# First norm on ScalarE, values of four tiles by column halves, loads issued as tiles are normed

## The edit

The norm of the first stage is applied by ScalarE, as an activation with scale `rstd` and bias `-mean * rstd`; VectorE makes `-mean`, ScalarE the product. Values are made in units of one tile and one column half, in the order `V_ORDER`: half 0 of tiles 0 to 3, half 1 of tiles 0 to 3, then both halves of each tile from 4 on. A unit has one of four banks. TensorE begins them in step 3 and not 4, and the projection of q and k follows tile 4 s + 4 in its own step, its rotation one step later and not two. x tiles from 4 on and the constants are issued one by one behind the norms of tiles 0 to 3. The ones in `va` are written by four tiles at a time, behind each group's q and k, and not all at the start.

```diff
--- before.py
+++ after.py
@@ -241,7 +241,7 @@
...
-        lnv = SB("lnv", [128, 2], F32); rstd = SB("rstd", [128, 2], F32)
+        nmean = SB("nmean", [128, 2], F32); nmr = SB("nmr", [128, 2], F32); lnv = SB("lnv", [128, 2], F32); rstd = SB("rstd", [128, 2], F32)
...
@@ -360,19 +360,30 @@
         def sp_ln1(e):
             sp_x_tile(e, 0)
             e.dma_start(mats, dconst["mats"]).then_inc(*idl.up("idb", by=16))
-            for t in (1, 2, 3, 4):
+            for t in (1, 2, 3):
                 sp_x_tile(e, t)
+
+            e.wait_ge(*h_rdy.at(0))
+            sp_x_tile(e, 4)
+            e.dma_start(par, dw["par"]).then_inc(*cst.up("par", by=16))
+            e.wait_ge(*h_rdy.at(1))
             e.dma_start(b_rep, dw["bv_rep"]).then_inc(*bvr.up("bv", by=16))
+            e.wait_ge(*h_rdy.at(2))
             sp_x_tile(e, 5)
-            e.dma_start(par, dw["par"]).then_inc(*cst.up("par", by=16))
+            e.dma_start(cosO, dconst["cosO"]).then_inc(*cst.up("cos", by=16))
+            e.wait_ge(*h_rdy.at(3))
             sp_x_tile(e, 6)
-            e.dma_start(cosO, dconst["cosO"]).then_inc(*cst.up("cos", by=16))
             e.dma_start(sinO, dconst["sinO"]).then_inc(*cst.up("sin", by=16))
             sp_x_tile(e, 7)
             e.dma_start(matsf, dconst["matsf"]).then_inc(*cst.up("matsf", by=16))
             e.dma_start(qks, dw["qks_rep"]).then_inc(*cst.up("all", by=16))
             for t in range(8, NT):
                 sp_x_tile(e, t)
+
+
+        V_ORDER = ([(t, 0) for t in range(4)] + [(t, 1) for t in range(4)]
+                   + [(t, h) for t in range(4, NT) for h in range(2)])
+        V_STEP = {th: n for n, th in enumerate(V_ORDER)}

         def dve_row_stats(e, ph, t, src):

@@ -383,6 +394,10 @@
                            src[:, i * 512:(i + 1) * 512]).then_inc(*bst.up(ph, t, i))
             e.wait_ge(*bst.at(ph, t, 1))
             e.bn_aggr(bnm[:, t % 2, :], bns[:, t % 2, :]).then_inc(*bst.up(ph, t))
+            if ph == 0:
+                e.wait_ge(*bst.at(ph, t))
+                e.tensor_scalar(nmean[:, t % 2:t % 2 + 1], bnm[:, t % 2, 0:1], -1.0, None, ALU.mult,
+                                ALU.bypass).then_inc(*bst.up(ph, t, "neg"))

         def act_row_rstd(e, ph, t):
             e.wait_ge(*bst.at(ph, t))
@@ -396,41 +411,32 @@
             e.memset(eps5, 1e-5).then_inc(*ini.up("eps5"))
             e.memset(eps18, 1e-18).then_inc(*ini.up("eps18"))
             e.memset(ln125, float(np.log(0.125))).then_inc(*ini.up("ln125"))
-            for t in range(NT + 7):
+            for t in range(NT + 5):
                 if t < NT:
                     e.wait_ge(*x_ld[t % 8].at(t))
                     dve_row_stats(e, 0, t, XS[t % 8])
-                if 1 <= t <= NT:
-                    dve_ln1_apply(e, t - 1)
-
-                s, r = divmod(t - 7, 4)
-                if t >= 10 and r == 3:
-                    for j in (2 * s, 2 * s + 1):
+
+                s, r = divmod(t - 6, 4)
+                for j in (2 * s, 2 * s + 1):
+                    if r == 0 and 0 <= s < 4:
+                        dve_qk_raw(e, 0, j)
+                    elif r == 1 and 0 <= s < 4:
+                        dve_qk_sin(e, 0, j)
+                    elif r == 2 and 0 <= s < 4:
                         dve_qk_max(e, 0, j)
-                if 6 <= t < NT + 6:
-                    if t == 6:
+                if 5 <= t < NT + 5:
+                    if t == 5:
                         e.wait_ge(*bvr.at("bv"))
-                    dve_v_evict(e, t - 6)
-                if 7 <= t and s < 4:
-                    for j in (2 * s, 2 * s + 1):
-                        if r == 0:
-                            dve_qk_raw(e, 0, j)
-                        elif r == 1:
-                            dve_qk_sin(e, 0, j)
+                    dve_v_evict(e, 2 * t - 10)
+                    dve_v_evict(e, 2 * t - 9)
             dve_bound(e, 0)

-        def dve_ln1_apply(e, t):
-            e.wait_ge(*rrs.at(0, t))
-            if t >= 2:
-                e.wait_ge(*h_tp.at(t - 2))
-            e.tensor_scalar(h1[t % 2], XS[t % 8], bnm[:, t % 2, 0:1], rstd[:, t % 2:t % 2 + 1],
-                            ALU.subtract, ALU.mult).then_inc(*h_rdy.up(t))
-
-        def dve_v_evict(e, t):
-            for h in range(2):
-                e.wait_ge(*v_mm.at(t, h))
-                pairs = lambda a: a[:, h * 512:(h + 1) * 512].rearrange("p (a d) -> p a d", a=8)
-                e.tensor_tensor(va[:, t, :, 2 * h, :], pairs(SC[t % 2]), pairs(b_rep), ALU.add).then_inc(*v_ev.up(t, h))
+        def dve_v_evict(e, n):
+            t, h = V_ORDER[n]
+            e.wait_ge(*v_mm.at(n))
+            pairs = lambda a: a.rearrange("p (a d) -> p a d", a=8)
+            e.tensor_tensor(va[:, t, :, 2 * h, :], pairs(BANK[n % 4]), pairs(b_rep[:, h * 512:(h + 1) * 512]),
+                            ALU.add).then_inc(*v_ev.up(n))

         def act_ln1(e):

@@ -440,6 +446,16 @@
             for t in range(NT + 1):
                 if t < NT:
                     act_row_rstd(e, 0, t)
+                    i = t % 2
+                    e.wait_ge(*bst.at(0, t, "neg"))
+                    e.wait_ge(*rrs.at(0, t))
+                    e.activation(nmr[:, i:i + 1], rstd[:, i:i + 1], AF.Identity,
+                                 scale=nmean[:, i:i + 1]).then_inc(*rrs.up(0, t, "mean"))
+                    e.wait_ge(*rrs.at(0, t, "mean"))
+                    if t >= 2:
+                        e.wait_ge(*h_tp.at(t - 2))
+                    e.activation(h1[i], XS[t % 8], AF.Identity, bias=nmr[:, i:i + 1],
+                                 scale=rstd[:, i:i + 1]).then_inc(*h_rdy.up(t))
                 if t >= 1:
                     e.wait_ge(*h_tp.at(t - 1))
                     e.copy(hT[:, :, (t - 1) * 128:t * 128],
@@ -455,7 +471,6 @@
                                 dw["wv_r"][c:c + 2, :, h * 512:(h + 1) * 512].rearrange("c p n -> p c n")
                                 ).then_inc(*wv_ld[4 * h + c // 2].up("wv", by=16))
             pool_wqk(e, 0)
-            e.memset(va[:, :, :, 1, :], 1.0).then_inc(*vones.up("ones"))
             for s in range(4):
                 for j in (2 * s, 2 * s + 1):
                     pool_qk_square(e, 0, j)
@@ -464,29 +479,33 @@
                         pool_wqk(e, g)
                 for j in (2 * s, 2 * s + 1):
                     pool_qk_sum(e, 0, j)
+                for t in range(4 * s, 4 * s + 4):
+                    e.memset(va[:, t, :, 1, :], 1.0).then_inc(*vones.up(t))
+            vones.up("ones", by=0)
             for c in range(DC):
                 if c == 0:
-                    e.wait_ge(*v_mm.at(NT - 1, 1))
+                    e.wait_ge(*v_mm.at(2 * NT - 1))
                 e.dma_start(wvo[:, c, :], dw["wo_r"][c]).then_inc(*wo_ld.up(c, by=16))

-        def pe_v(e, t):
-            for h in range(2):
-                if t >= 2:
-                    e.wait_ge(*v_ev.at(t - 2, h))
-                for c in range(DC):
-                    if t == 0 and c % 2 == 0:
-                        e.wait_ge(*wv_ld[4 * h + c // 2].at("wv"))
-                    i = e.matmul(SC[t % 2][:, h * 512:(h + 1) * 512], HT(c, t * 128, 128),
-                                 wvo[:, c, h * 512:(h + 1) * 512], start=c == 0, stop=c == 7)
-                i.then_inc(*v_mm.up(t, h))
+        def pe_v(e, n):
+            t, h = V_ORDER[n]
+            e.wait_ge(*hT_ev.at(t))
+            if n >= 4:
+                e.wait_ge(*v_ev.at(n - 4))
+            for c in range(DC):
+                if t == 0 and c % 2 == 0:
+                    e.wait_ge(*wv_ld[4 * h + c // 2].at("wv"))
+                i = e.matmul(BANK[n % 4], HT(c, t * 128, 128), wvo[:, c, h * 512:(h + 1) * 512],
+                             start=c == 0, stop=c == 7)
+            i.then_inc(*v_mm.up(n))

         def pe_ln1(e):
             e.wait_ge(*idl.at("idb"))
-            for t in range(NT + 6):
-
-                s, r = divmod(t - 5, 4)
-                if t >= 9 and r == 0:
-                    for j in (2 * s - 2, 2 * s - 1):
+            for t in range(NT + 4):
+
+                s, r = divmod(t - 4, 4)
+                if r == 3 and s >= 0:
+                    for j in (2 * s, 2 * s + 1):
                         pe_qk_norm(e, 0, j)
                 if t < NT:
                     e.wait_ge(*h_rdy.at(t))
@@ -496,14 +515,14 @@
                         i = e.transpose(TP1[t % 2][:, c * 128:(c + 1) * 128],
                                         h1[t % 2][:, c * 128:(c + 1) * 128], idb)
                     i.then_inc(*h_tp.up(t))
-                if 4 <= t < NT + 4:
-                    e.wait_ge(*hT_ev.at(t - 4))
-                    pe_v(e, t - 4)
-                if t >= 5 and s < 4:
+                if 3 <= t < NT + 3:
+                    pe_v(e, 2 * t - 6)
+                    pe_v(e, 2 * t - 5)
+                if 0 <= s < 4:
                     for j in (2 * s, 2 * s + 1):
                         if r == 0:
```

(5 more changed lines are left out.)

## What the kernel has to compute

```python
def _layernorm(x, axis=-1, eps=1e-5):
    m = jnp.mean(x, axis=axis, keepdims=True)
    v = jnp.var(x, axis=axis, keepdims=True)
    return (x - m) / jnp.sqrt(v + eps)

def _L0_attn_ref(hidden_states, Wq, bq, Wk, bk, Wv, bv, Wo, bo):   # 16 heads of 64
    ...
    q = heads(hidden_states @ Wq + bq)
    k = heads(hidden_states @ Wk + bk)
    v = heads(hidden_states @ Wv + bv)
    ...
    q = _apply_3d_rope(q, f_ids, h_ids, w_ids, d_dim)
    k = _apply_3d_rope(k, f_ids, h_ids, w_ids, d_dim)
    attn = jnp.einsum('bhqd,bhkd->bhqk', q, k) * scale
    attn = jax.nn.softmax(attn.astype(jnp.float32), axis=-1).astype(q.dtype)
    ctx = jnp.einsum('bhqk,bhkd->bhqd', attn, v)
    ctx = ctx.transpose(0, 2, 1, 3).reshape(B, N, D)
    return ctx @ Wo + bo

# x: (8, 2048, 1024); one sequence of (2048, 1024) for each core
x = x + _L0_attn_ref(_layernorm(x, axis=-1), ...)
x = x + _L0_ffn_ref(_layernorm(x, axis=-1), ...)   # two layers of local attention and a gated MLP
```

## Baseline

| | before |
|---|---|
| time, median of 3 runs | 2481.31 us (2475.65 to 2489.61) |
| the profiled execution, its own time | 2479.38 us |
| span of its slowest core (core 3) | 2477.2 us |
| spans of all cores | 2457.4 to 2477.2 us |
| mean granted TensorE clock of the cores | 0.951 to 0.955 |
| busy over the span: PE / DVE / ACT / POOL | 87% / 40% / 48% / 32% |
| busy from 0 to 20 us: PE / DVE / ACT / POOL | 2.02 / 11.62 / 4.19 / 14.11 us |
| busy from 20 to 44.6 us: PE / DVE / ACT / POOL | 9.48 / 8.44 / 5.43 / 0.00 us |
| first exponential of the outer attention | 141.25 us |

### Profiler output for the unedited kernel

One profiled execution on the slowest core, in us unless ns is written; L12 is line 12 of the kernel. 1 busy time (PEld: TensorE's weight loads), 2 busy tenths in 40 slices (PEclk: granted clock), 3 DMA queues, 4 the chain that ended last, 5 costly groups with the idle time before them and its releaser, 6 DMA issues.

```text
span 2477.2 us, 32022 instructions; the slowest of 8 cores (2457.4 to 2477.2 us)
## 1 busy us (share of the span) xinstructions
PE 2158.2 (87%) x9936; PEld 863.2 (35%) x9936; DVE 985.2 (40%) x1431; ACT 1180.3 (48%) x1461; POOL 781.6 (32%) x991
## 2 busy tenths in 40 slices
PE   4899999999988777776999999997778699999995
PEld 2422222222223432222444444442223244444443
DVE  4644444444415646656212222125665422222213
ACT  2169999999994226664231111014666333111100
POOL 2232222222204536566112511225555511321100
PEclk9899999999999889888999999999988799999996
DMA  8120000000015400020643465420002344445437
GB/s 212 26 44 9 10 1 9 10 1 1 16 54 111 157 5 13 5 39 1 98 61 54 71 101 77 95 42 9 9 5 39 55 69 65 77 75 77 82 60 246
DMA packets 59359, 135.73 MB, mean 55 GB/s; under 512 B 6464, under 2 KB 11072, under 8 KB 59200
## 3 DMA queue, kind: packets, MB, share of 16 engines
q0 software_dynamic: 45376, 84.95, 22.6%
q1 hardware_dynamic: 13824, 48.75, 6.1%
HBM read 201.83 MB, written 16.78 MB: 88 GB/s over the span
## 4 chain that ended last, share of the span: by engine, by line
PE 67%; ACT 10%; DMA 7%; issue 7%; DVE 5%; POOL 3%; DVEq 0%; SPq 0%; ACTq 0%; POOLq 0%
PE SC L1471 22%; PE CX L1543 6%; PE FL L1543 6%; PE CX L656 6%; PE SC L642 5%; ACT E L695 5%; PE FL L542 4%; PE FL L974 3%; PE SC L479 2%; PE CX L1147 2%; DMA x1s<-xt 2%; PE SC L938 2%; DMA wvo<-wv_r 2%; ACT Ei L1122 1%; PE SC L1111 1%
## 5 line engine op out<-in xcount | busy, mean ns | idle before, releaser
L1471 PE MATMUL SC<-hn,w 128*128 128x512 bf16 x2752 | 615.5, 386 | 47.5 <-ACT hn L1384 16.2
L695 ACT ACTIVATE E<-SC,negB 128x1024 bf16<-128x1024 f32 x512 | 538.8, 1118 | 24.1 <-PE SC L642 21.2
L1471 PEld LDWEIGHTS SC<-hn,w 128*128 128x128 bf16 x2752 | 272.0, 99 | 390.2 <-issue 78.2
L1485 ACT ACTIVATE gg<-SC,params 128x512 bf16<-128x512 f32 x168 | 115.2, 687 | 445.7 <-PE SC L1471 445.6
L1507 DVE SCALAR_TENSOR_TENSOR h<-SC,params,gg 128x512 bf16<-128x512 f32 (+1 forms) x176 | 131.9, 750 | 489.6 <-ACT gg L1485 480.4
L656 PE MATMUL CX<-E,va 128*128 128x512 bf16 x1024 | 304.2, 381 | 1.2 <-DVE CB L731 0.9
L642 PE MATMUL SC<-qT,kT 64*128 64x512 bf16 x1024 | 201.0, 386 | 39.0 <-ACT E L695 31.9
L1122 ACT ACTIVATE Ei<-SC,negBi 128x1024 bf16<-128x1024 f32 x144 | 154.0, 1083 | 68.1 <-PE SC L1111 67.6
L542 PE MATMUL FL<-hT,wqk 128*128 128x512 bf16 x512 | 178.9, 386 | 0.0
L578 POOL TENSOR_TENSOR sq<-qraw 128x512 bf16<-128x512 bf16 x64 | 66.5, 1038 | 350.1 <-DVE qraw L553 350.1
L1441 POOL DMA_DIRECT2D w<-w1g_t x84 | 44.8, 533 | 375.1 <-PE SC L1471 373.6
(11 more groups left out here) (142 smaller groups left out, 2578.6 us busy)
## 6 DMA issues: line engine op xcount, KB each, us to landing
w<-w_t POOLq DMA_DIRECT2D x64, 352.0 KB, 5.8
w<-w1a_t POOLq DMA_DIRECT2D x84, 256.0 KB, 4.9
w<-w1g_t POOLq DMA_DIRECT2D x84, 256.0 KB, 4.0
ctxT<-x SPq DMA_DIRECT2D x16, 512.0 KB, 18.3
xt<-x SPq DMA_DIRECT2D x16, 512.0 KB, 4.7
x1s<-xt SPq DMA_DIRECT2D x16, 512.0 KB, 5.5
xr<-x1s SPq DMA_DIRECT2D x16, 512.0 KB, 5.8
out<-xr SPq DMA_DIRECT2D x16, 512.0 KB, 6.6
```

Of the source, the lines that this page charges most:

```text
L695: e.activation(E[n % 4], SC[n % 2], AF.Exp, bias=negB[:, g % 2:g % 2 + 1], scale=0.125).then_inc(*ex.up(g, n))
L1471: m = e.matmul(ps, w1[slot][:, c * 128:(c + 1) * 128], hn[:, c, hf * 512:(hf + 1) * 512], start=c == 0, stop=c == 7)
L1485: e.activation(gg[hf], SC[1][:, hf * 512:(hf + 1) * 512], AF.Gelu, bias=b1g_sb[:, l, u:u + 1]).then_inc(*f_gl.up(l, ms, u, hf))
```

## Measured

The edit saved 0.60% of the run time.

| | before | after |
|---|---|---|
| time, median of 22 runs each | 2481.61 us | 2466.14 us |
| ratio after / before, 95% interval | | 0.9940 (0.9927 to 0.9953) |
| the profiled execution, its own time | 2479.38 us | 2460.86 us |
| span of its slowest core (core 3 in both) | 2477.2 us | 2459.3 us |
| spans, mean of the 8 cores | 2467.0 us | 2452.1 us |

The change is 15.5 us faster by the medians. The ratio leaves out disturbed runs, in which the cores of a die showed a lower clock; by the ratio the gain is 14.9 us (11.7 to 18.1).

What follows compares the result with a forecast made beforehand. The prediction took TensorE in the first stage to be bound by weights, then by VectorE's order of work. Start 4.5, gaps 12.6, low clock -2 and tail 1 summed to 16 us, so 2465 us, range 2454 to 2476.

Steps and rivals of the forecast that it cites:

- The gaps: First stage, 63 to 74 and 90 to 101 us: TensorE's waits for VectorE's norm and slow matmuls go, together 12.6 us.
- The start: Up to the first q and k projection: weights there at 45 to 48 us, projection's end about 50, 4 to 5 us saved.
- a low clock: At the first projection: the long wait ahead of it leaves the clock low once, 2 us given back.
- The tail: After the last values, before attention's first exponential: shrinks by 1 us at best.
- The late memsets: On GpSimd in the first stage: they fit into its idle time; no size given.
- the sum: Whole first stage: 4.5 + 12.6 - 2 + 1 = 16 us, all coming off the end.
- The rival: First stage: ScalarE's longer chain and the halves' evictions leave two more gaps, 12.6 us, 2494 us; chance of slower 0.05.

## Review

### Why the prediction was right

It forecast 2465 us, in a range of 2454 to 2476, for the changed kernel; it takes 2466.14 us against 2481.61 before, 15.5 us less.

**The main cause** of the gain is that TensorE no longer waits for VectorE to apply the first norm. In program order VectorE did so behind the sine product, which waited for TensorE's rotation, so on core 3 TensorE stood still twice for 4.0 us, its granted clock fell to 0.50, and the 16 matmuls behind each gap took 5.7 to 5.8 us instead of 3.45. From the end of the first projection to the first exponential, on the mean of the cores, the stage took 86.1 us before and takes 71.8 now: 14.3 of the 18.0 us that it gained. With the norm alone moved to ScalarE, in the kernel before, that stretch takes 74.8 us (11.3 less), the waits shrink from 8.1 us to 2.1, attention starts 10.2 us sooner, and the ratio is 0.9955 (0.9940 to 0.9970), about 11 us of the whole change's 15. With the whole change TensorE is busy in all 66 us behind its first projection, on core 3.

The rest of the change isn't small, and the two overlap. With all of it but the norm on ScalarE, the same stretch takes 80.4 us (5.7 less), the projection ends 4.8 us sooner, attention starts 10.5 us sooner, and the ratio is 0.9965 (0.9952 to 0.9978), about 9 us. Put as terms:

- **The gaps.** The forecast gave 12.6 us for the two gaps, 4.0 of wait and 2.3 of slow matmuls each. The stretch from the first projection's end to the last values takes 13.6 us less on core 3: the mechanism is right, the size a little low. It left out the eight transposes behind each gap, which took 1.01 us instead of 0.61. The forecast named three things that would remove the gaps: the norm on ScalarE, statistics two tiles nearer, evictions a tile later. The first removes the long gaps by itself; two waits of 1.1 us for ScalarE's norm remain. The others, together with the rest of the change and the norm back on VectorE, remove the long gaps too but leave eight waits of up to 1.2 us, 7.5 us together; three of these, 3.5 us, stand behind norms that GpSimd's late memsets had slowed. Statistics and evictions weren't tried apart. And the evictions aren't later by a tile: before and after they come two steps behind their matmuls, and only stand behind VectorE's work on q and k in a step, no longer ahead of it.
- **The start.** The forecast said that the early values would end in a wait for the weights of q and k, and they do: TensorE waited 14.9 us. It put the weights at 45 to 48 us and the projection's end at about 50, 4.5 us sooner, and took off 2 us for a low clock. 45 to 48 us and the 3.45 us of a projection at full clock make 48.5 to 51.5, with 50 in the middle, so the 2 us were a term of their own, and together the two gave 2.5 us. The projection began at 45.4 us, took 5.27 us, 1.8 more than 3.45, and ended at 50.6: 4.0 us sooner. So the clock was priced well, and the start was mis-sized by 1.3 us, since the weights of q came at the early end of the range.
- **What moved the weights.** With all loads issued at once, the later weight lands 43.3 us after its issue instead of 40.6, and the projection starts 3.2 us later and ends as late as in the kernel before; with whole tiles instead of halves the stage loses 1.6 us. The Trainium skill, "DMA: Bandwidth & Descriptors", section "SWDGE vs HWDGE vs iDMA", says that each DMA engine goes round-robin between the queues of the two kinds of issue; by that, x tiles issued by SyncE slow the weights issued by GpSimd. The traces agree in direction: the later weight lands 43.3, 40.6 and 37.9 us after its issue, the longer the x tiles are held back. But with the same held-back loads and the ones of the value tiles written at the start it landed 2.8 us later on the mean of the cores (43.2 against 40.4), so the size isn't firm. One reading was too narrow: that this one weight sets the start. Loaded ahead of the second value halves it let the projection start at 31.5 us, and attention started 0.5 us sooner, no more, as the last value weights then landed at 50.3 us. The bound is the last of the first stage's weights, whichever it is.
- **The tail** shrank by 1.2 us, where 1 was forecast. The late memsets cost nothing that could be seen, with the norm on ScalarE; with the norm on VectorE they slow three of the norms.

So the stage gained more than the sum had it: 18.8 us on core 3 and 18.0 us on the mean of the cores, against 16. The whole time gained less than the stage, 15.5 us. In the profiled executions 3.1 us of the 18.0 are missing at the end, and 2.9 of them between the first and the last exponential of the two inner layers (968.9 us before, 971.8 after, mean of the cores), which the change doesn't touch. In five of the other kernels that were run, with the same code there, this stretch took 971.9 to 974.9 us, so it looks as if the profiled execution of before was a quick one: its cores' spans have a mean of 2467.0 us, where the executions of that kernel that the ratios of the experiments count lie at 2470.2 and 2469.3 us in two series. Whether the 2 to 3 us are the spread of executions or a real cost further on isn't settled. The forecast took for granted that what the stage loses comes off the end. That it met the measured time within about 1 us is luck in part: a stage gain put 2 us too small and none lost later cancelled.

The rival, two more gaps and 2494 us, did not come. ScalarE's norm takes longer (1240 ns where VectorE took 814) but lies in idle time, and on core 3 no transpose behind the first projection waits for it. That needs the rest of the change: with the norm alone moved, the transposes did wait for it, twice for 1.1 us.

### What to carry to other kernels

When an engine works in program order, look at what stands in front of the operation that another engine waits for: moving that operation to an idle engine took the wait away, though it runs slower there. A gap of 4.0 us on a busy TensorE cost 6.7 us on core 3, because of the lower clock behind it (16 matmuls in 5.7 us instead of 3.45, eight transposes in 1.01 instead of 0.61), while eight gaps of up to 1.2 us cost only themselves. Reordering loads ahead of such a stage pays only as far as the last one of them lands sooner; an early start of work that ends in a wait for it is worth little.

### What the runs showed of the hardware

**The clock behind a long wait.** In the changed kernel TensorE is nearly idle from 30 to 45 us and the clock falls (window):

```profile
30.00:45.00 15.00, 0.52 (x3) 0.02 (x1) 1.65 (x4) 2.92 (x5) 0.00 (x0) 0.67 1.05 244
```

The kernel before got two matmuls for each weight piece that landed, about 3 us apart. That didn't hold the clock up. The same window on core 1 and on core 3, and the value matmuls of core 3 right behind it (durations in ns, least, median, most):

```profile
30.00:45.00 15.00, 3.03 (x6) 0.41 (x6) 0.57 (x1) 0.00 (x0) 0.00 (x0) 0.58 1.06 245
```

```profile
30.00:45.00 15.00, 3.91 (x9) 0.55 (x8) 0.69 (x1) 0.00 (x0) 0.00 (x0) 1.00 1.08 251
```

```profile
L479 PE MATMUL SC<-wvo,hT x6: 585/631/632, 44.7 to 47.6; 128*128 128x512 bf16 x6
```

The 1.00 of core 3 is a trap. Its trace has no record of the clock before 48.8 us, and without a record the profile shows 1.00. The matmuls tell: 631 ns each, as in the changed kernel at a recorded clock of 0.50 (634 ns), where at 1.00 they take 379. The seven other cores show 0.58 to 0.62. So the low clock at the start isn't new with the change: before, the 16 value matmuls ahead of the first projection took 4.6 us instead of 3.45; now the projection takes 5.27. A granted clock of 0.50 is 1.2 GHz, 1.00 is 2.4; the Trainium skill, "TensorE: Matmul & The Clock Gate", Part 1, says that "the default state is throttled, and activity releases the throttle". These rows agree.

Equal gaps don't cost the same on each core. All eight cores of the kernel before have the same two waits of 4.0 us. Behind them the 16 matmuls take, in the timelines, 4.7 and 5.3 us on cores 2 and 4, and 5.9 to 6.2 us on cores 1, 3, 5 and 7, where 3.62 is the time at 1.00.

**A lower clock under full load, on some cores only.** With the ones of the value tiles written at the start, cores 2 and 3 had a clock of 0.81 from 60 to 120 us, though on core 3 TensorE never stood still, while cores 0 and 1 of the same die had 1.00. Windows of core 3 and then of core 0:

```profile
60.00:120.00 60.00, 60.00 (x290) 27.98 (x289) 39.41 (x74) 27.38 (x46) 14.87 (x16) 0.81 0.24 36
```

```profile
60.00:120.00 60.00, 59.12 (x328) 28.77 (x325) 42.90 (x81) 24.48 (x41) 17.71 (x20) 1.00 0.18 35
```

The same 16 value matmuls take 4.38 us in the timeline of core 3, not 3.62, and its attention starts at 141.6 us where core 0's starts at 123.9. A single profiled core can mislead by as much as the whole change is worth.

**A norm beside a memset.** The first norms on VectorE in the kernel before: the longest is six times the median, and it ran from 10.99 us beside GpSimd's 7.01 us memset, and ended 0.5 us after it.

```profile
L426 DVE TENSOR_SCALAR h<-ctxT,bnm,rstd x16: 793/814/5039, 11.0 to 110.4; 128x1024 bf16<-128x1024 f32 x16
```

With the norm on VectorE but the memset moved away from the start, the first norm takes 0.79 us, and those that now meet GpSimd's shorter memsets take 1.79, 1.80 and 3.34. On ScalarE all 16 norms take 1239 to 1241 ns beside the same 7.01 us memset. The Trainium skill, "GPSIMD Engine Reference", section "Specifications", says that GpSimd shares its SBUF interfaces with VectorE; these rows agree.
